# Causal masks moved from TensorE's products to VectorE's maxima and GpSimd's selections, with tables spread by TensorE, key rows written by engines and new engine orders

**Profile.** How to read it: one execution, slowest core, us unless ns; L and a number is a source line. 1 busy time by engine, 2 the same in 40 slices (tenths; PEclk the granted TensorE clock), 3 DMA queues, 4 the chain that set the end, 5 groups by cost and what they waited for, 6 DMA issues and landing times.

```text
span 797.4 us, 15800 instructions
## 1 busy us (share of the span) xinstructions
PE 700.7 (88%) x5760; PEld 612.2 (77%) x5760; DVE 414.7 (52%) x1072; ACT 320.2 (40%) x731; POOL 149.6 (19%) x251
## 2 busy tenths in 40 slices
PE   7468899899999999999999979986977999999990
PEld 4347778778878878878878858775867999999990
DVE  1362565875775875785785763536341222222214
ACT  3304435435535525535535514423432444444430
POOL 5030010111211210310310200311053112212110
PEclk8659899989999989999999975787978999999996
DMA  7964232233232224224223236654031111111117
GB/s 127 180 135 88 54 94 28 66 84 39 81 88 35 81 60 63 81 65 58 81 71 51 71 84 176 200 151 139 16 134 49 43 42 41 43 41 42 41 36 242
DMA packets 45823, 65.75 MB, mean 82 GB/s; under 512 B 7352, under 2 KB 34651, under 8 KB 45491
## 3 DMA queue, kind: packets, MB, share of 16 engines
q1 hardware_dynamic: 41955, 56.93, 30.5%
q0 software_dynamic: 3792, 7.81, 3.0%
HBM read 25.40 MB, written 11.05 MB: 46 GB/s over the span
## 4 chain that ended last, share of the span: by engine, by line
PE 66%; DVE 14%; issue 5%; DMA 5%; SPq 4%; ACT 3%; POOL 2%; DVEq 0%; ACTq 0%; POOLq 0%
PE ps L2199 9%; PE ps L2182 6%; PE ps L2183 6%; PE ps L1848 5%; PE ps L1849 5%; PE ps L2063 4%; DVE max_rows_a L1273 3%; PE ps L1892 3%; PE ps L1958 3%; PE ps L2011 3%; PE ps L1973 3%; PE ps L2082 2%; PE ps L2104 2%; PE ps L1934 2%; PE ps L1961 2%
## 5 line engine op out<-in xcount | busy, mean ns | idle before, releaser
L2182 PE MATMUL ps<-rows_t,w_tile 97*128 97x128 f32 x468 | 92.0, 278 | 1.3 <-DVE rows_t L1528 1.3
L2183 PE MATMUL ps<-rows_t,w_tile 96*128 96x128 f32 x468 | 91.4, 277 | 0.0
L2199 PE MATMUL ps<-w_exp,hid_t 128*128 x468 | 86.9, 337 | 3.4 <-issue 1.9
L2199 PEld LDWEIGHTS ps<-w_exp,hid_t 128*128 128x128 f32 x468 | 78.3, 196 | 5.7 <-issue 5.7
L1519 DVE COPY w_tile<-w_exp 96x768 f32 x39 | 21.9, 562 | 108.9 <-PE ps L2183 106.4
L2182 PEld LDWEIGHTS ps<-rows_t,w_tile 97*128 97x128 f32 x468 | 74.0, 194 | 2.0 <-DVE rows_t L1528 1.6
L909 ACT ACTIVATE probs_a<-ps 98x392 f32<-98x392 f32 x96 | 48.4, 504 | 61.2 <-PE ps L1961 60.3
L2183 PEld LDWEIGHTS ps<-rows_t,w_tile 96*128 96x128 f32 x468 | 71.7, 193 | 0.0
L702 POOL DMA_INDIRECT y_dram<-y_out,tile_x x39 | 37.4, 960 | 143.0 <-DVE y_out L1536 139.8
L1346 DVE TENSOR_REDUCE max_b<-ps 128x3 f32<-128x384 f32 x96 | 47.7, 548 | 23.1 <-PE ps L2082 22.5
L1934 PE MATMUL ps<-ks_a,q_rows_a 128*98 128x196 f32 x192 | 37.4, 328 | 23.2 <-DVE max_rows_a L1273 13.3
(11 more groups left out here) (245 smaller groups left out, 1587.5 us busy)
## 6 DMA issues: line engine op xcount, KB each, us to landing
w_exp<-in_e_w SPq DMA_DIRECT2D x16, 576.0 KB
s_q<-staged_a SPq DMA_DIRECT2D x64, 96.0 KB
ks_a<-staged_a SPq DMA_DIRECT2D x32, 192.0 KB, 3.4
qs_b<-staged_b SPq DMA_DIRECT2D x32, 192.0 KB, 3.0
ks_b<-staged_b SPq DMA_DIRECT2D x32, 192.0 KB, 3.3
tile_x<-xs_dram SPq DMA_DIRECT2D x39, 97.0 KB, 2.0
w_exp<-y_dram SPq DMA_DIRECT2D x8, 384.0 KB, 5.7
x_in<-in_x SPq DMA_DIRECT2D x8, 192.0 KB, 3.3
```

Source lines behind the costliest of these rows:

```text
L2182: pe.matmul(dst, w1_tile[t % 2][:, 0, cols], rows_t[t % 2][:, 0, :], start=True, stop=False)
L2183: ins = pe.matmul(dst, w1_tile[t % 2][0:DC, 1, cols], rows_t[t % 2][0:DC, 1, :], start=False, stop=True)
L2199: ins = pe.matmul(TILE_Y[:, 0:D], hid_t[t % 2][:, f, :], w_exp[:, bass.ds(e, 1), 2 * MLP + f * D:2 * MLP + (f + 1) * D].rearrange("p e d - ...
```

**Old kernel.**

| what | before |
|---|---|
| median of 3 runs (lowest to highest) | 801.58 us (798.9 to 807.12) |
| profiled execution, its own time | 799.21 us |
| its span | 797.4 us |
| TensorE products busy | 700.7 us, 88% |
| VectorE busy | 414.7 us, 52% |
| ScalarE busy | 320.2 us, 40% |
| GpSimd busy | 149.6 us, 19% |
| 25 to 50 us: TensorE busy, granted clock, share of the transfer engines | 12.12 us, 0.51, 0.97 |
| 250 to 310 us: TensorE, VectorE, ScalarE, GpSimd busy | 56.70, 40.67, 27.72, 11.52 us |
| 640 us to the end (expert tiles): TensorE busy, clock | 136.20 of 157.40 us, 0.96 |
| GpSimd's 128 x 384 addition with two inputs (L651) | 1,010 ns each |

**Computes.**

```python
# block 0: windowed attention (14 x 14 windows of a 16 x 16 image) with relative position tables
attn = jnp.einsum('bqc,bkc->bqk', q * scale, k)
rel_h = jnp.einsum('bhwc,hkc->bhwk', r_q, Rh)
rel_w = jnp.einsum('bhwc,wkc->bhwk', r_q, Rw)
attn = (attn.reshape(-1, WS, WS, WS, WS) + rel_h[:, :, :, :, None] + rel_w[:, :, :, None, :]).reshape(-1, N, N)
attn = jax.nn.softmax(attn, axis=-1)
out = jnp.einsum('bqk,bkc->bqc', attn, v)
...  # projection, layer norm, GELU network, residuals
# block 1: causal attention over the 256 pixels of an image, 12 heads of 16
score = jnp.einsum('bhtd,bhsd->bhts', Q, K) * scale
causal = jnp.tril(jnp.ones((T, T), dtype=bool))
score = jnp.where(causal[None, None, :, :], score, jnp.asarray(-jnp.inf, dtype=score.dtype))
attn = jax.nn.softmax(score, axis=-1)
out = jnp.einsum('bhts,bhsd->bhtd', attn, V)
...  # projection, then a mixture of 8 experts, each token to its best 2
```

**Change tried.** Causal attention: the mask products are gone. VectorE's reduction becomes two instructions that add the mask while they take the maximum; GpSimd sets to zero what lies above the diagonal in the probabilities (`keep_b`), and the value products wait for it. Ramp: the tables are loaded once per half and spread over the partitions by a product with a matrix of repeated unit blocks; constant key rows are written by ScalarE and VectorE. Filling products on TensorE in image 0's ramp are spread over more places. The orders of all engines are merged anew.

```diff
             def max_b_of(h):
...
-                    masked(bank, mask_q)
-                    pe.matmul(bank[:, 0:P], qs_b[:, h, 0:P], ks_b[:, h, 0:P],
-                              start=False, stop=True, skip_group_check=True)
+                    pe.matmul(bank[:, 0:P], qs_b[:, h, 0:P], ks_b[:, h, 0:P], start=True, stop=True)
                     pe.matmul(bank[:, P:3 * P], qs_b[:, h, P:2 * P], ks_b[:, h, 0:2 * P],
-                              start=False, stop=True, skip_group_check=True).then_inc(m_ps_b, 1)
+                              start=True, stop=True).then_inc(m_ps_b, 1)
...
             def scores_b(h):
                 bank = BANK_C[:, h % 2]
-                masked(bank, mask_k)
                 for k in range(2):
                     ins = pe.matmul(bank[:, k * TOK:TOK + k * P], ks_b[:, h, k * P:(k + 1) * P],
-                                    qs_b[:, h, k * P:TOK], start=False, stop=True, skip_group_check=True)
+                                    qs_b[:, h, k * P:TOK], start=True, stop=True)
...
             def reduce_b(h):
                 def go(i):
                     dv.wait_ge(m_ps_b, HEADS * i + h + 1)
-                    ins = dv.tensor_reduce(max_b3[:, h, :], BANK_C[:, h % 3, 0:384].rearrange("p (a k) -> p a k", a=3),
-                                           AX.X, ALU.max, negate=True).then_inc(m_sb_b, 1)
-                    if h == HEADS - 1:
-                        dv.wait_ge(m_sb_b, HEADS * (i + 1))
-                        dv.tensor_tensor(max_b[:, :], max_b3[:, :, 1], max_b3[:, :, 2], ALU.min).then_inc(mx_b, 1)
+                    bank = BANK_C[:, h % 3]
+                    for q, cols, mask in ((0, slice(0, P), mask_q[:, 0, :]),
+                                          (1, slice(P, 3 * P), mask_q[:, 1:3, :].rearrange("p a k -> p (a k)"))):
+                        ins = dv.tensor_tensor_reduce(
+                            bank[:, cols], bank[:, cols], mask, -1.0, 3.0e38, ALU.add, ALU.min,
+                            max_b[:, q, h:h + 1])
+                    ins.then_inc(m_sb_b, 1)
...
+            def keep_b(p):
+
+                def go(i):
+                    gp.wait_ge(pr_b, HEADS * i + 2 * p + 2)
+                    for k in range(2):
+                        part = probs_b[:, p % 3, :, k * TOK:k * TOK + P]
+                        ins = gp.affine_select(part, part, [[0, 2], [1, P]], ALU.is_ge, 0.0, base=0, channel_multiplier=-1)
+                    ins.then_inc(kept_b, 1)
+                return go
...
             def values_b(g):
...
+                    pe.wait_ge(kept_b, PAIRS * i + 2 * g + 2)
+                    if g:
+                        pe.wait_ge(dn_b, GROUPS * i + g)
...
-        rel_loads = tuple((dst[s + r:s + r + HD], a["rel_tables"][s:s + HD, at]) for dst, at in (
-            (rel_raw, slice(0, 24)), (rel_rest, slice(24, 2 * WS))) for s in (0, SLOT) for r in range(0, SLOT, HD))
+        rel_loads = (*((slot_rows[r + REL:r + SLOT], a["slot_rows"][r + REL:r + SLOT]) for r in (0, SLOT)),
+                     *((rel_raw[s:s + HD], a["rel_tables"][s:s + HD, :, s:s + SLOT]) for s in (0, SLOT)))
...
-                     *each_slot(ks_a, slot_rows, KEYS))
+                          [SLOT - MAXROW - 1, HEADS, TOK])),)
...
-        mlp_loads = (*each_slot(ks_b, slot_rows, TOK), *by_packs(w_out_a, a["w_out_a"]), (w_fc1[:, :, :], a["w_fc1"]), (b_fc1[:, :], a["b_fc1"]),
+        mlp_loads = (*((ks_b[r + REL:r + SLOT, :, :].bitcast(F32), ks_a[r + REL:r + SLOT, :, 0:TOK].bitcast(F32))
+                       for r in (0, SLOT)), *by_packs(w_out_a, a["w_out_a"]), (w_fc1[:, :, :], a["w_fc1"]), (b_fc1[:, :], a["b_fc1"]),
...
+            def spread_tables(i):
+                if i == 0:
+                    pe.wait_ge(rel_in, REL_IN)
+                    pe.wait_ge(rel_set, 1)
+                    pe.matmul(SPREAD_H.rearrange("p (t k) -> p t k", k=WS), spread[:, :], rel_raw[:, 0:WS, REL:REL + WS],
+                              start=True, stop=True)
+                    pe.matmul(SPREAD_W.rearrange("p (t k) -> p t k", k=WS), spread[:, :],
+                              rel_raw[:, WS:2 * WS, REL + WS:REL + 2 * WS], start=True, stop=True)
+                    pe.matmul(SPREAD_Q, spread[:, :], rel_raw[:, 0, 0:REL], start=True, stop=True).then_inc(spread_ps, 1)
...
+            def key_rows(half):
+                def go(i):
+                    if i == 0:
+                        ac.wait_ge(rel_in, REL_IN)
+                        heads = slice(half * PAIRS, (half + 1) * PAIRS)
+                        ac.activation(ks_a[REL:SLOT, heads, :], slot_rows[REL:SLOT].unsqueeze(1).to_broadcast(
+                            [SLOT - REL, PAIRS, KEYS]), ACT.Copy).then_inc(key_rows_set, 1)
+                return go
...
+                    dv.tensor_copy(ks_a[SLOT + REL:P, :, :], slot_rows[SLOT + REL:P].unsqueeze(1).to_broadcast(
+                        [SLOT - REL, HEADS, KEYS])).then_inc(key_rows_set, 1)
```

```diff
-                    attend_b(2)(i)
-                    attend_b(3)(i)
-                for i in a:
-                    rel_columns(1)(i)
-                for i in c:
-                    attend_b(4)(i)
-                    attend_b(5)(i)
-                for i in b:
-                    transpose_m(i)
...
+                    attend_b(2)(i)
+                    values_b(0)(i)
+                    attend_b(3)(i)
+                for i in b:
+                    transpose_m(i)
+                for i in c:
+                    attend_b(4)(i)
+                    values_b(1)(i)
+                    attend_b(5)(i)
+                for i in b:
+                    fc1(0)(i)
```

More of the change, by code:

```diff
@@ L578, in last @@
                 tile_rows(1)
+                for i in c:
+                    row_b(i)
+                    clear_row_b(i)
                 tile_rows(2)
@@ L731, in step @@
                     rstds("m")(i)
-                for i in d:
-                    scatter(i)
                 for i in c:
+                    keep_b(0)(i)
+                    keep_b(1)(i)
+                    keep_b(2)(i)
+                    keep_b(3)(i)
+                    keep_b(4)(i)
+                    keep_b(5)(i)
                     rstds("g")(i)
@@ L752, in last @@
             def last(c, d, e):
+                for i in d:
+                    twins(i)
                 for i in c:
@@ L830, in tables_high @@
                         rows = slice(s, s + REL)
[L831 to L834, removed]
+                        for first, at, part in ((0, s + REL, SPREAD_H), (WS, s + REL + WS, SPREAD_W)):
+                            ac.activation(rel_w[rows, first:first + WS, at:at + WS],
+                                          part[rows].rearrange("p (t k) -> p t k", k=WS), ACT.Copy)
+                        ac.activation(rel_w[rows, 0:WS, s:s + REL], SPREAD_Q[rows].unsqueeze(1).to_broadcast(
+                            [REL, WS, REL]), ACT.Copy).then_inc(rel_set, 1)
+            def key_rows(half):
[6 more added lines that the diff above has]
+                return go
             def pad_values(i):
@@ L1013, in ramp @@
                     gelu(0)(i)
+                for i in a:
+                    split(i)
+                for i in b:
                     gelu(1)(i)
                     gelu(2)(i)
-                for i in a:
-                    split(i)
             def step(a, b, c, d):
@@ L1034, in step @@
                     queries_a(i)
+                for i in b:
+                    exp_a(0)(i)
+                    exp_a(1)(i)
                 for i in c:
@@ L1099, in drain @@
                     exp_b(1)(i)
+                for i in b:
+                    channels_m(i)
+                for i in c:
                     exp_b(2)(i)
@@ L1123, in last @@
                 tile_w1(0)
+                for i in c:
+                    row_b(i)
                 tile_w1(1)
+                for i in c:
+                    exp_b(0)(i)
+                    exp_b(1)(i)
                 tile_b2(0)
+                for i in c:
+                    exp_b(2)(i)
                 tile_gelu(0)
                 for i in c:
-                    row_b(i)
+                    exp_b(3)(i)
+                    exp_b(4)(i)
+                    exp_b(5)(i)
                 tile_w1(2)
@@ L1591, in step @@
                     reduce_a(1)(i)
+                for i in d:
+                    choose(i)
+                for i in b:
+                    reduce_a(2)(i)
+                    reduce_a(3)(i)
+                for i in c:
+                    low_queries_b(i)
                 for i in a:
@@ L1615, in step @@
                     masks_set(i)
-                for i in b:
-                    normalise_a(0)(i)
+                for i in a:
+                    low_keys_a(i)
                 for i in c:
@@ L1621, in step @@
                     reduce_b(2)(i)
+                for i in b:
+                    normalise_a(0)(i)
+                for i in c:
                     reduce_b(3)(i)
```

(110 more changed lines are left out.)

455 lines of the change are left out of this document (205 added, 250 removed).

**Outcome.** The edit cost 4.9% of the run time.

The changed kernel took 836.71 and 837.54 us, 1.0488 times the kernel before (95% interval 1.0369 to 1.0606). The median of all four executions was 847.95 us against 800.24 us, because the two others, of 858.36 and 871.59 us, ran in a slower state with a lower granted clock, and the ratio leaves them out. It is slower. The profiled execution took 837.54 us, its span 835.8 us against 797.4 us.

The account below looks back on a forecast made before the run. TensorE was taken to set the pace, busy 56.70 of 60 us in the body. Masks -20, VectorE +4, ramp -9 and merged orders -7 sum to -32 us: 769 us, between 748 and 790.

Parts of the forecast that it names:

- a higher clock in the ramp: Ramp: more filling products on TensorE may hold the clock higher; no separate size, within the ramp's 9 us.
- 7 us of TensorE's idle time: Merged orders: 3.3 us idle a step over some six steps, a third of it won, counted as 7 us.
- All of them lie on TensorE where it is nearly full, so I count 20 us as won.: Causal attention: 192 mask products at 0.124 us are 23.8 us of TensorE, of which 20 us count as won.
- VectorE's price: Causal maxima: a second instruction costs 12 x 0.18 = 2.1 us an image, mostly in slack; 4 us charged over the run.
- The prediction's way to a slower kernel: In-order GpSimd's selections stall TensorE about 2 us per group, 3 groups, 8 images; with longer reductions about 815 us; slower 0.05.
- at most 700 ns forecast: GpSimd: each of 12 selections of 256 elements an image takes at most 0.7 us, 8 us an image.
- not 9: Ramp: fewer table loads, key rows off the transfers, s_q sooner and perhaps a higher clock win 9 us.
- with VectorE's row sums as the limit, as the prediction foresaw: Ramp: taking the key rows away alone wins only about 1 us, since VectorE's row sums end at 42.77 us.
- The rotated queries, which were to come some 7 us sooner: Ramp: s_q, which the rotated query products wait for, lands some 7 us sooner and pulls the VectorE row chain along.

**Why the prediction was wrong.**

The forecast was 769 us, a gain of 32 us; the changed kernel lost some 37 us (837 us against a median of 800.24 us before).

**The main cause is TensorE's clock.** The change left TensorE with less work and with more short stalls, and behind those its granted clock fell to half. Over the six steps of the middle the mean clock went from 0.96 to 0.89 and the time from 360.15 to 392.43 us, 32.28 of the 38.4 us by which the span grew. With filling products, which nobody reads, put into four of these stalls of a step, the clock was 0.96 again, the steps took 370.15 us, and the kernel took 816.95 us. The filling products shortened no wait and were 66 products more in these steps, so that run shows the cause: 22.28 of the 32.28 us were the clock's. The Trainium skill, "TensorE: Matmul & The Clock Gate", section "HAM oscillation — how this bites in real kernels", tells of a kernel in which TensorE's waits for transfers, of about 3 to 5 us, bring the half clock back again and again. The rows here agree in kind, at 0.89 with the stalls open and 0.96 with them filled, but not in size: the stall ahead of the longest fall lasted 1.13 us. The prediction read the share of busy time and priced every product at full clock; it reckoned with a higher clock in the ramp and never with a lower one in the steps.

**The stalls came mostly from the merged orders, which were to win 7 us of TensorE's idle time.** The largest is the one ahead of the window queries. It grew from 0.2 to 1.1 us, since the value projection that used to cover it was moved ahead. Three of the six further falls of the clock in the steps, 47.5 us at half clock, began right behind it, and filling that stall alone brought the kernel to 824.26 us. Moving the projection back behind only moved the wait, to the last window maxima (1.15 us), and the kernel took 833.48 us, no proven difference. The orders also cost at full clock: with the mask products put back in the new orders, two steps at clock 0.97 took 62.55 and 60.90 us, against 59.46 and 59.77 us before. And with the stalls filled the six steps stay some 10 us longer than before with the old masks put back (370.00 us) as with the new ones (370.15 us); with the old ones, only the orders and the filling products can account for it.

**The step that failed first in the sum: "All of them lie on TensorE where it is nearly full, so I count 20 us as won."** It took 0.124 us for each mask product, by its share of the columns, and nearly all of that as time won. Measured was 0.12 us for a mask ahead of the maxima (two heads' distance fell from 0.35 to 0.23 us where nothing else held them), but only 0.05 us for one ahead of the second scores (from 0.31 to 0.25 us a head). Of that little was left: in a step at full clock TensorE was busy 0.9 us less than with the old masks put back, not 24 x 0.124 = 3.0 us less, and idle 1.5 us more. With the old masks put back beside the filling products the six steps took 370.00 us, without the mask products 370.15 us, both at clock 0.96, so at equal clock they won nothing. The time went into waits: VectorE empties a ring of three banks, and needs about 0.63 us a head where TensorE needs 0.23; and TensorE waits about 1.0 us a step for GpSimd's selections and 0.5 us for the row of the maxima, where with the old masks it waited 0.2 us for the row and for no selections.

**VectorE's price was right, its place was not.** Forecast were 2.1 us an image more, "mostly in its slack". The six steps show 268.30 us of busy time, against 258.23 us with the old masks put back in the same orders: 1.7 us an image. But a head became four instructions, two maxima and two reads of the accumulator of 139 ns, and TensorE waits for them in the ring.

**GpSimd did not stall TensorE as feared.** The prediction's way to a slower kernel was that TensorE would wait 2 us for GpSimd's selections in each of 24 groups, which gave about 815 us. A selection took 407 ns against at most 700 ns forecast, and TensorE waited for selections 5.1 us in the whole run. That this time was nearer than the forecast is luck, since the mechanism was another. In a kernel with the old orders and the selections behind the scatters in GpSimd's queue, these waits came to 42.3 us and the kernel took 861.34 us; the merge of the orders avoided that.

**The ramp won 4.95 us, not 9.** The first maxima start at 39.65 instead of 43.88 us, with VectorE's row sums as the limit, as the prediction foresaw. The rotated queries, which were to come some 7 us sooner, did land 7.5 us sooner (22.01 against 29.55 us), but TensorE came to them only 1.8 us sooner. It had waited 4.70 us for window copies on GpSimd, one of which lasted 5.53 us beside VectorE's writing of key rows, and then had 20 filling products to do, from 23.66 us to the start of the query products at 27.80 us.

**What stays open.** The drain (the step of the last image's attention) lost 7.81 us and the end, with the expert tiles, 3.26 us. The drain's clock fell too (0.73 before, 0.66 after), but nothing was filled there, and no run separates the clock from the waits in it. Nor is it shown why the stall ahead of the window queries is followed by a fall in three steps and not in two, nor why one fall lasted 37.5 us.

**What to carry to other kernels.**

Work that is taken off a nearly full TensorE is won only if whatever feeds it keeps up; otherwise it turns into short stalls, and with a falling clock these cost many times their length. After a change of order, look first at the granted clock by stretch, beside the idle time of TensorE, and then at what it did ahead of each fall. What a product costs is read from the distance of starts with it and without it: its share of the columns was right here for one kind of mask and more than twice too high for the other. A few products that nobody reads, put into a stall, are a cheap test of whether a wait costs its own length or the clock.

**What the runs showed of the hardware that was not expected.**

A stall of about 1.1 us was followed by a fall of the granted clock to half in three steps of five, and the half clock then lasted 37.5 us in one of them, with TensorE busy throughout, while the other falls in the six steps were over within 7 us. The kernel before has one as long, in its drain, from 469.5 us on.

In the ramp GpSimd's six window copies took 6.55 us while VectorE copied 32 x 5424 elements, and ended 0.2 us behind that copy; before, with VectorE idle, the same six copies took 1.24 us. Five of the six took 0.2 to 0.35 us, as before. All the rest is one copy, which began 0.09 us behind the start of VectorE's copy and ended 0.07 us behind its end:

```profile
10.17 5.53 POOL L641 COPY x_tw<-xt_a 97x28 f32<-97x28 f32 x1
```

The five other runs with this ramp have one such copy each, of 5.4 to 5.5 us, always the first to begin behind the start of VectorE's copy; the run with the old ramp has none (196 to 345 ns). So GpSimd's copy seems to be held until VectorE's is through, and TensorE's wait of 4.70 us for the window copies goes back to it. No run moved VectorE's copy alone.
